# A two-layer transformer kernel: maximum rows placed directly below the product rows, and later loads moved into the first layer

### What does this kernel compute?

```python
x = L0_attn_hidden_states                                     # 16 x 512 x 128, float32
x = x + _L0_attn_ref(_layernorm(x), w_attn, b_attn, w_proj, b_proj)   # causal, 16 heads of 8
x = x + _L0_ffn_ref(_layernorm(x), Wg, bg, W1, b1, W2, b2)            # 8 experts, 2 taken
x = x + _L1_attn_ref(_layernorm(x), w_Q, w_K, w_V)                    # not causal
x = x + _L1_ffn_ref(_layernorm(x), w_gate, w_up, w_down)              # blockwise FP4 values
```

```python
w = einsum('bhnd,bhmd->bhnm', q, k) * rsqrt(D)      # D = 8
w = softmax(where(mask, w, NEG)); attn = einsum('bhnm,bhmd->bhnd', w, v)
```

### What does the change do?

The three maximum rows move from rows 96 to 98 of the stacks to rows 72 to 74. The first scores read 72 rows instead of 96, the second 75 instead of 128. The rows from 64 on of the stacks are no longer zeroed; instead rows 64 to 127 of both key stacks are filled with minus ones, of which rows 64 to 71 are overwritten by the products' stacks. The first block loads only batches 0 to 2 of x. Batches 3 to 15 are loaded one at each body of the first layer's SyncE stream (13 bodies), after the stack of group 2, and the weights of the FP4 layer and the experts' w2 once in body 1. x gets one semaphore for each batch.

```diff
-MAXROW = 96
+MAXROW = STACK
+EARLY = 3
+
+def load_rows(m, dram, sp, b):
+    sp.dma_start(m["x"][:, b, :].rearrange("p (t e) -> p t e", t=TT),
+                 dram["x"][b].rearrange("(t p) e -> p t e", p=P)).then_inc(m["x_loaded"][b], 16)
+
+def load_later_weights(m, dram, sp):
+    for slot, rows, width, src in fp4_weights(dram):
+        sp.dma_start(m["fp4_w"][0:rows, slot, 0:width], src).then_inc(m["fp4_loaded"], 16)
+    sp.dma_start(m["w2"][:, :, :, :], dram["w2"].rearrange("p (e c) d -> p e c d", e=NE)
+                 ).then_inc(m["experts_loaded"], 16)
...
-            pool.wait_ge(set_, 15)
-            zero(nc.gpsimd, m["k_stack"][1], k_cleared[1])
-            for i in range(2):
-                zero(nc.gpsimd, m["q_stack"][i], q_cleared)
...
-            zero(nc.vector, m["k_stack"][0], k_cleared[0])
             for i in range(2):
-                dve.wait_ge(k_cleared[i], 1)
-                rows = m["k_stack"][i][MAXROW:MAXROW + PARTS, :, :].rearrange("p h t -> p (h t)").bitcast(F32)
-                nc.vector.memset(rows, MINUS_ONES).then_inc(k_cleared[i], 1)
+                rows = m["k_stack"][i][P // 2:P, :, :].rearrange("p h t -> p (h t)").bitcast(F32)
+                nc.vector.memset(rows, MINUS_ONES).then_inc(k_set, 1)
...
-            for b in range(NB):
-                sp.dma_start(m["x"][:, b, :].rearrange("p (t e) -> p t e", t=TT),
-                             dram["x"][b].rearrange("(t p) e -> p t e", p=P)).then_inc(m["x_loaded"][min(b, 2)], 16)
-            for slot, rows, width, src in fp4_weights(dram):
-                sp.dma_start(m["fp4_w"][0:rows, slot, 0:width], src).then_inc(m["fp4_loaded"], 16)
-            sp.dma_start(m["w2"][:, :, :, :], dram["w2"].rearrange("p (e c) d -> p e c d", e=NE)
-                         ).then_inc(m["experts_loaded"], 16)
+            for b in range(EARLY):
+                load_rows(m, dram, sp, b)
...
                 if r["p"]:
                     stack(i + 2, n + 2, 2)
+                if layer == 0 and EARLY <= n + 2 + EARLY < NB:
+                    load_rows(m, dram, sp, n + 2 + EARLY)
+                if layer == 0 and n == 1:
+                    load_later_weights(m, dram, sp)
...
-                nc.tensor.matmul(bank[:, 0:keys(t)], q_stack[n % 2][0:MAXROW, h, t * P:(t + 1) * P],
-                                 k_stack[n % 2][0:MAXROW, h, 0:keys(t)], start=True, stop=True).then_inc(s_mm, 1)
+                nc.tensor.matmul(bank[:, 0:keys(t)], q_stack[n % 2][0:STACK, h, t * P:(t + 1) * P],
+                                 k_stack[n % 2][0:STACK, h, 0:keys(t)], start=True, stop=True).then_inc(s_mm, 1)
...
-                last = nc.tensor.matmul(bank[:, first(t):S], k_stack[n % 2][:, h, t * P:(t + 1) * P],
-                                        q_stack[n % 2][:, h, first(t):S], start=True, stop=not causal)
+                last = nc.tensor.matmul(bank[:, first(t):S], k_stack[n % 2][0:MAXROW + PARTS, h, t * P:(t + 1) * P],
+                                        q_stack[n % 2][0:MAXROW + PARTS, h, first(t):S], start=True, stop=not causal)
...
-                    dve.wait_ge(x_loaded[min(n, 2)], 16 * (1 if n < 2 else NB - 2))
+                    dve.wait_ge(x_loaded[n], 16)
```

More of the change, by code:

```diff
@@ L141, in load_constants @@
         set_ = ctx.enter_context(nc.semaphore("constants_set"))
-        q_cleared = ctx.enter_context(nc.semaphore("q_stacks_cleared"))
-        k_cleared = [ctx.enter_context(nc.semaphore(f"k_stack{i}_cleared")) for i in range(2)]
+        k_set = ctx.enter_context(nc.semaphore("k_stacks_set"))
         block = ctx.enter_context(nc.Block())
-        def zero(eng, stack, cleared):
-            eng.memset(stack[P // 2:P, :, :].rearrange("p h t -> p (h t)").bitcast(U32), 0).then_inc(cleared, 1)
         @block.gpsimd
@@ L1787, in build @@
         m["fill_at"] = mem.sb("fill_at", [P, NE], I32)
-        m["x_loaded"] = [mem.sem(f"x_loaded{i}") for i in range(3)]
+        m["x_loaded"] = [mem.sem(f"x_loaded{i}") for i in range(NB)]
         m["fp4_w"] = mem.sb("fp4_w", [P, 2 * len(CHUNKS) + 1, HID])
```

### What does the profiler show before the change?

One profiled execution on the slowest core, in us unless ns is written; L12 is line 12 of the kernel. 1 busy time (PEld: TensorE's weight loads), 2 busy tenths in 40 slices (PEclk: granted clock), 3 DMA queues, 4 the chain that ended last, 5 costly groups with the idle time before them and its releaser, 6 DMA issues. The chain is left out here.

```text
span 2538.9 us, 45095 instructions
## 1 busy us (share of the span) xinstructions
PE 2113.6 (83%) x13771; PEld 1157.1 (46%) x13922; DVE 1656.8 (65%) x4922; ACT 1353.5 (53%) x3013; POOL 979.1 (39%) x1649
## 2 busy tenths in 40 slices
PE   2899999999995445999928999999999999757676
PEld 1345455555543434999912333333333333135555
DVE  3778788888854643222108888888888888276764
ACT  0466666666672101444403777777777777644333
POOL 5333323333303774000065554455544541055452
PEclk9899999999996555999957999999999999978878
DMA  5221222222211112444412222222222211000000
GB/s 164 68 82 60 82 72 79 75 75 79 72 33 33 44 45 88 140 145 142 130 55 80 63 75 80 74 64 64 74 78 77 64 56 52 1 5 17 13 13 21
DMA packets 154206, 173.62 MB, mean 68 GB/s; under 512 B 38440, under 2 KB 122096, under 8 KB 153840
## 3 DMA queue, kind: packets, MB, share of 16 engines
q1 hardware_dynamic: 144320, 153.33, 19.8%
q0 software_dynamic: 8192, 16.79, 2.3%
q10 hardware_dynamic: 1456, 0.60, 0.1%
HBM read 119.78 MB, written 49.28 MB: 67 GB/s over the span
## 5 line engine op out<-in xcount | busy, mean ns | idle before, releaser
L621 ACT ACTIVATE l_probs<-bank 128x512 f32<-128x512 f32 (+3 forms) x2048 | 972.5, 520 | 455.7 <-PE bank L534 222.7
L518 PE MATMUL bank<-k_stack,q_stack 96*128 96x512 bf16 (+3 forms) x2048 | 708.5, 351 | 83.5 <-DMA k_stack<-scratch 58.9
L705 DVE TENSOR_REDUCE l_rowmax<-bank 128x1 f32<-128x512 f32 x1024 | 642.7, 683 | 151.5 <-PE bank L518 151.5
L531 PE MATMUL bank<-q_stack,k_stack 128*128 128x512 bf16 x1897 | 633.8, 341 | 13.5 <-ACT l_probs L621 12.8
L702 DVE CUSTOM_DVE_ANT_0 bank<-bank,mask_rows_q 128x512 f32<-128x512 f32 (+3 forms) x1024 | 478.2, 518 | 146.4 <-PE bank L518 140.4
L547 PE MATMUL bank<-l_probs,v_aug 128*32 128x512 f32 (+3 forms) x4096 | 464.1, 525 | 19.2 <-ACT l_oT L661 16.6
L531 PEld LDWEIGHTS bank<-q_stack,k_stack 128*128 128x128 bf16 x2048 | 198.8, 98 | 469.0 <-ACT l_probs L621 294.7
L469 POOL CAST l_rowmax_parts<-l_rowmax 128x16 bf16<-128x16 f32 x128 | 25.4, 198 | 804.8 <-DVE l_rowmax L702 432.9
L518 PEld LDWEIGHTS bank<-k_stack,q_stack 96*128 96x128 bf16 x2048 | 201.3, 98 | 261.6 <-DMA k_stack<-scratch 67.4
L534 PE MATMUL bank<-mask_rows_k,ident_bf 128*128 128x128 bf16 x1024 | 217.6, 219 | 12.0 <-DVE l_rowmax L702 6.8
L1483 ACT ACTIVATE experts_hT<-bank,experts_b 128x256 f32<-128x256 f32 x288 | 118.4, 471 | 157.7 <-PE bank L1455 157.6
(11 more groups left out here) (227 smaller groups left out, 2692.7 us busy)
## 6 DMA issues: line engine op xcount, KB each, us to landing
q_stack<-scratch SPq DMA_DIRECT2D x384, 96.0 KB
k_stack<-scratch SPq DMA_DIRECT2D x384, 96.0 KB
experts_w<-in_w SPq DMA_DIRECT2D x72, 256.0 KB, 2.5
scratch<-l_q_parts SPq DMA_DIRECT2D x32, 384.0 KB, 2.7
scratch<-l_k_parts SPq DMA_DIRECT2D x32, 384.0 KB, 3.3
experts_rows<-rows_in SPq DMA_DIRECT2D x72, 128.0 KB, 2.1
rows_out<-experts_y SPq DMA_DIRECT2D x72, 128.0 KB, 2.1
q_stack<-l_rowmaxT SPq DMA_DIRECT2D x384, 4.0 KB, 2.3
```

What stands on the lines that cost most here:

```text
L518: nc.tensor.matmul(bank[:, 0:keys(t)], q_stack[n % 2][0:MAXROW, h, t * P:(t + 1) * P], k_stack[n % 2][0:MAXROW, h, 0:keys(t)], start=True, ...
L531: last = nc.tensor.matmul(bank[:, first(t):S], k_stack[n % 2][:, h, t * P:(t + 1) * P], q_stack[n % 2][:, h, first(t):S], start=True, stop ...
L621: nc.scalar.activation(probs[:, u % PSLOTS, c0:S], st_bank[bank_of(u)[0]][:, c0:S], ACT.Exp, scale=SCALE).then_inc(exp_done, 1)
L705: nc.vector.tensor_reduce(rowmax[:, g % 2, c:c + 1], scores, X_AXIS, ALU.max).then_inc(max_done, 1)
```

### How fast was the old version?

| | |
|---|---|
| median of 3 runs | 2540.02 us (2536.34 to 2543.45) |
| the profiled execution | 2540.66 us, span 2538.9 us |
| PE busy | 2113.6 us, 83% of the span |
| DVE busy | 1656.8 us, 65% |
| ACT busy | 1353.5 us, 53% |
| POOL busy | 979.1 us, 39% |
| mean granted TensorE clock | 0.906 |

### What happened to the run time?

The edit cost 0.54% of the run time.

| | before | after |
|---|---|---|
| median | 2541.24 us (10 runs) | 2553.45 us (10 runs, 2548.7 to 2560.33) |
| ratio to before | | 1.0054, 95% interval 1.0037 to 1.0070 |
| profiled execution, span | 2538.9 us | 2562.9 us |
| its mean granted clock | 0.906 | 0.899 |

By the ratio the change costs 13.7 us (0.0054 times 2541.24 us; the medians differ by 12.2 us). The profiled execution of after (2564.63 us) lies above all of the ten timed ones, so its 24 us are more than the typical loss. Its trace is used for where the time goes, the timed runs for how much it is.

A forecast was written before the change was run, and what follows sets the result against it. The prediction took TensorE to bound both attention layers in steady state, with operand rows free. Its terms, -10.7 + 5.5 + 5 = -0.2 us on 2540.0 us, gave a likeliest 2539 us, range 2528 to 2552 us.

The forecast's parts named there:

- Step 1: TensorE in both attention layers: 96 and 128 operand rows becoming 72 and 75 was expected to change nothing.
- Step 2: First block: three row loads, then VectorE's two fills end last, engines released at about 9.2 us; first scores earlier, -10.7 us.
- Step 3: First layer's SyncE queue: the weights' loads delay the store of group 3's maxima once by 8 to 9 us; +5 us.
- Step 4: First layer's SyncE stream: each row load's 256 KB takes 1.0 us, about half counted in some 11 bodies; +5.5 us.
- strongest way to slower: First layer: each row load delays its body by the full 1.0 us, the weights by 8.5 us; +8.8 us, 2549 us.

### Why the prediction missed: the rows were taken as free, and they held the clock

The main cause of the slower time is the narrower matmuls: while they read fewer rows, TensorE's granted clock fell to half at nearly every short gap of the first attention layer. With only the row part of the change (first scores over 72 rows instead of 96, second over 75 instead of 128) and every load in its old place, the kernel took 2558.4 us against 2541.23 us, +15.8 us by its ratio (12.7 to 18.8). The whole change measured +13.7 us (9.4 to 17.8). With the row part alone but the second scores put back to 128 rows, the ratio to before was 0.9997 (0.9978 to 1.0016).

**Step 1, the rows: wrong, and this decided it.** The prediction said that the rows of an operand are not what TensorE pays for, and set the term to 0. At full clock that is so: 382 ns for the second scores over 128 rows and 383 ns over 75, and 53.0 us for each body of the second attention layer behind its first in both kernels. The Trainium skill, TensorE: Matmul & The Clock Gate, "LDWEIGHTS (loading the stationary operand)", says the same of weight loads, that columns count and not the contraction rows; this trace agrees, with 97 ns over 128 and 97 ns over 75 rows. What the rows did change is how TensorE's clock stood a gap. At the start of a body of the first layer TensorE waits up to about 2 us for the next key stack. In the two traced kernels with 96 and 128 rows, 5 of 10 such gaps of 1.3 us or more were followed by a fall to 1.2 GHz, each of 3.4 us; in the four with 72 and 75 rows it was 19 of 20, and 15 of these falls lasted 6.8 us. In the layer behind 100 us the clock was low for 6.8 us in the kernel before, for 37.4 us with the row part alone and for 44.4 us with the whole change, and bodies with a long fall took mostly 47 to 48 us instead of 43 to 45. The timed runs link rows and time directly, the traces link the slow bodies to the low clock; how the chip comes to lower its clock for fewer rows is not shown. The Trainium skill, the same page, "HAM oscillation — how this bites in real kernels", describes waits for DMA after which the clock drops and the next matmuls start slow; the trace agrees that the falls begin in such a wait or within 2 us behind it (here waits of 0.8 to 2.5 us, and the long one for the weights). In these traces fewer rows made a fall more frequent and longer.

**Step 2, the start: right.** Moving most loads out of the first block and dropping the zeroed rows was to bring the first scores forward. Forecast 10.7 us, measured 10.85 us (first scores at 40.06 us instead of 50.91 us). Three row loads instead of 24 transfers left SyncE free at 2.35 us, and VectorE's two fills of 3.47 us then ended last.

**Step 3, the weights in body 1: right path, wrong delay, too small.** The weights' loads were to delay the store of group 3's maxima and so ScalarE's next copy, for 5 us, because their data would hold the queue for 8 to 9 us, part of it hidden. That copy waited 7.00 us in the profile after instead of 0.51 us, the clock fell in the wait, and the body took 54.88 us instead of 43.41 us. Of the 6.5 us of longer wait, 4.6 us are SyncE issuing the stores later, because issuing the nine loads took it 6.3 us; the prediction priced the bytes and not the issuing. (The small weights are also 528 KB by the profile's page, not some 400.) With only the weights moved to the layer's end, where the queue is nearly empty, the loss went from 13.7 to 4.6 us: 9.1 us, give or take about 5 us. The step also had no price for the clock, which fell in this wait for 6.8 us.

**Step 4, the 13 row loads between the stacks: right mechanism, probably too large.** Half a microsecond in each of 11 bodies, 5.5 us in all. With them the waits at the copies of the maxima were 8.0 us in all, against 3.1 us in the kernel before and 1.3 us with the row loads ahead of all stacks. That is the wait that was forecast, but moving the loads ahead saved only 1.3 us of time, give or take about 4 us, so that 5.5 us are not excluded.

**The sum.** Forecast -10.7 + 0 + 5.5 + 5 = -0.2 us. By the traces and runs it is -10.8 for the start, +15.8 for the rows, +9.1 for the weights and +1.3 for the row loads, 15.4 us, against 13.7 us measured for all together, which agree within their intervals. The prediction's strongest way to slower, 2549 us, was built from the loads alone and had the main cause wrong as well. The range of 2528 to 2552 us had no term for the rows; that it ended only 1.5 us under the measured 2553.45 us is no sign that its sum was nearly right.

What stays open: whether every row counts or whole groups of them, since the kernel before with its second scores over 99 rows gave 1.0011 (0.9992 to 1.0029); and what share the 24 rows of the first scores have. By the times it is between nothing and about 4 us, but with 72 rows there and 128 in the second scores the clock still fell at 5 of 5 gaps of 1.3 us or more, for 23.8 us in all.

### What carries over to other kernels?

Zeroed rows of a matmul's operand cost nothing at full clock (382 against 383 ns here), and where TensorE has short gaps they can keep the clock up; before they are cut, look at the granted clock at each gap, not at the matmul's duration. Taking the gap away first should make the cut safe, but no run here tested that. A bulk load moved off the start is put where the queue is empty, not ahead of a small store that another engine already waits for: a wait of 0.35 us for that store was the sign that a delay would show almost in full. Count the issuing engine's time as well as the bytes: nine loads took SyncE 6.3 us to issue.

### What did the runs show of the hardware that was not expected?

TensorE's granted clock depended on how many rows its matmuls read. With 72 and 75 rows, gaps of 1.6 to 1.8 us dropped it to half for 3.4 or 6.8 us, and six of seven gaps of only 0.7 to 1.3 us did so too. With 96 and 128 rows, of which 24 and 53 hold zeros, the kernel before went through gaps of 1.69 and 1.78 us at full clock, and none of six gaps of 0.7 to 1.3 us was followed by a fall. Each long fall made its body 3 to 4 us longer (47.5 us against 43.0 to 44.3 us).
